# A fused decoder block on one core: key projection ahead of the query's, rope sum and query transposes ahead of the weights', and a few first and last steps in another order

## The chip, the cores and the metric

The kernel runs on one NeuronCore of a Trainium2 chip. The metric is the device time of one execution in microseconds (us). It is compiled once and launched once; all inputs lie in HBM in the layouts that the host code at the end of the file prepares, and the output is written back to HBM.

## The reference, cut to what matters

One decoder block over 8 sequences (B) of 256 tokens (T) with 256 features (D), in float32: gated slot attention, a retention over a second input, and a feed-forward network, each followed by a residual and a layer norm.

```
x = layernorm(x + attn(x))                     # gated slot attention, 4 heads, 64 slots
    q, k = swish(x Wq), swish(x Wk);  v = x Wv;  f = logsigmoid(x Wf) / 8;  s = 1 - exp(f)
    hk = hk * exp(f) + k s^T;  p = softmax(q hk / 8);  hv = hv * exp(f) + s v^T;  o = p hv
    attn = (o * rsqrt(mean(o^2) + eps) * g) Wo
x = layernorm(x + xattn(x, ctx))               # retention, 16 heads of 16
    q, k, v = x RQ, ctx RK, ctx RV;  q, k rotated (rope) and scaled by position
    ret = (q k^T * decay mask) v;  normalised per head;  gate = silu(x GW + GB)
    xattn = (ret * gate) OW + OB
x = layernorm(x + gelu(x W1 + b1) W2 + b2)     # 256 -> 1024 -> 256
```

## The kernel before

Each sequence is two chunks of 128 tokens, which the kernel handles at once as tiles of 128 x 512. The recurrence over tokens is replaced by matrices within a chunk and a carried state between the two. Every large product is computed in three passes: both operands are split into an upper part of reduced precision and the rest (`h` and `l` at the end of a name), and upper x upper, upper x lower and lower x upper are summed in PSUM. A projection (`project`, L484, and `p_qk`, L380) is therefore 12 matmuls of 128x128 by 128x256.

The work on a sequence is cut into stages, and the stages of up to four sequences are interleaved in one `step(p, a, b, c)`: projections of sequence `p`, attention of `a`, retention of `b`, normalisation and output of the retention of `c`. The steps are `step(2, 1, 0, None)`, then a loop for i = 3 to 7 of `step(i, i-1, i-2, i-3)`, then `step(None, 7, 6, 5)`. Before the first stands a hand-written start (projections of sequence 0, the eight forget gates `forget(n)`, attention of sequence 0), after the last a hand-written end in which the rest of the last sequence's retention is interleaved with the first 512-row tile of the feed-forward network; three more such tiles follow.

Nothing plans the order at run time: each of the five engines has its own list of instructions, written out in the blocks `tensor` (L333), `scalar` (L825, ACT), `vector` (L1184, DVE), `gpsimd` (L1598, POOL) and `sync` (L269, all DMAs), and they meet at semaphores only. Each engine works its list strictly in order, so a wait holds back all that stands behind it on that engine.

What the change touches:

- Bank 6 of PSUM receives the query projection (`p_qk(p, 6, Wq2, s_qp)`, L728), bank 5 the key projection (L729). ACT takes the tanh of half of each (`p_tanh`, L869) into the one tile `th`, DVE makes `qTs` and `kTs` of it (`p_swish`, L1202; semaphores `s_q`, `s_k`). ACT may overwrite `th` only when DVE has used it. Before, the order is query and then key; the query's gating stands behind `a_normed` on DVE, the key's behind `split_bank(onT, ...)`. Bank 5 is next written by the output projection of attention, `a_project` (L495), which waits for `s_onT` and `s_k`; bank 6 by the retention's value projection `b_v` (L516), which waits for `s_q`. `a_scores` (L400) needs both.
- SP's `load_rows` (L309) reloads `xTp` once `s_kp` says that the key projection, the last reader, is done; the load of W2 (L320) likewise.
- In the middle of a step PE runs `a_state`, `b_state`, `a_paT` (4 transposes of the decayed softmax weights `pa` into bank 3), `b_qxT` (4 transposes of the rotated query `qx` into bank 1), then `b_project`, `b_scores`, `a_weights`. ACT copies bank 3 to `paT` (L935) and then bank 1 to `qxP` (two copies) and `qxT` (L974 to L982). `b_scores` (L554) waits for `qxP` and `qxT`. DVE makes `pa` in `a_decayed` (L1274, called after `rope_q`) and `qx` in `b_rope_sum` (L1317), in this order, and then `rgTl` by `split_bank(rgT, ...)`, for which `b_project` waits.
- POOL has two waits whose data it does not need for the operation behind them: `f_kept` waits until DVE has shifted the logits, and the split of `xTp` waits for `s_qx`, the rope sum (L1677 to L1684).
- In the start: `a_paT(0)`, `a_state(0)`, `a_weights(0)`, `forget(6)`, and `a_onT(0)`, `a_decay(1)` on PE; `p_tanh(0, 6, ...)`, `p_v(0)` on ACT. In the end: `ffn_down(0, 1)`, 12 matmuls, behind `b_state(7)` on PE, and `b_rgT(6)` after it.

Of the kernel before, what the change touches and what calls it, by code (L numbers as in the profile page):

```python
# [21 lines left out]
B, T, D = 8, 256, 256  # L22
# [14 lines left out]
def decoder_kernel(nc, x_tok, x_feat, c_feat, wq, wk, wv, wf, gcol, wo, rq, rk, rv, gw, gb, ow, ob,  # L37
# [230 lines left out]
    with block:  # L268
        @block.sync  # L269
        def _(sp):  # L270
# [38 lines left out]
            def load_rows(i):  # L309
                sp.wait_ge(s_kp, i)  # L310
                sp.dma_start(xTp[:], x_feat[i]).then_inc(s_xTp, 16)
                sp.wait_ge(s_x1, NC * (i - 1))
                sp.dma_start(xres[:], x_tok[i - 1]).then_inc(s_xres, 16)
                sp.wait_ge(s_bvp, i - 1)
                sp.dma_start(cT[:], c_feat[i - 1]).then_inc(s_cT, 16)

            with sp.Fori(2, B) as i:
                load_rows(i)
            sp.wait_ge(s_kp, B)
            sp.dma_start(W2[:], w2).then_inc(s_w_down, 16)  # L320
            sp.wait_ge(s_x1, NC * (B - 1))
# [12 lines left out]
        def _(pe):  # L334
# [208 lines left out]
            def b_qxT(i, b=1):  # L543
                pe.wait_ge(s_kxT, i + 1)
                transposes(bank[b], qx, s_qx, i + 1, s_qxTp)
# [128 lines left out]
            def step(p, a, b, c):  # L674
# [21 lines left out]
                if b is not None:  # L696
                    b_state(b)
                if a is not None:
                    a_paT(a)
                if b is not None:  # L700
                    b_qxT(b)
                if c is not None:
# [22 lines left out]
                if late:  # L725
                    b_k(a, 5)
                if p is not None:
                    p_qk(p, 6, Wq2, s_qp)  # L728
                    p_qk(p, 5, Wk2, s_kp)  # L729
                if b is not None:  # L730
# [25 lines left out]
            forget(4)  # L756
            forget(5)
            a_paT(0)
            a_state(0)
            a_weights(0)  # L760
            forget(6)
            p_v(1)
            a_out(0)
            p_qk(1, 6, Wq2, s_qp)
            p_qk(1, 5, Wk2, s_kp)
            b_k(0)
            a_onT(0)
            a_decay(1)
            forget(7)
# [10 lines left out]
            ffn_up(0, 3)  # L780
            b_x1T(i)
            b_q(i)
            b_gate(i)
            b_state(i)
            ffn_down(0, 1)
            b_rgT(i - 1)
# [39 lines left out]
        def _(act):  # L826
# [202 lines left out]
            def split_down_weights(n):  # L1029
                act.wait_ge(s_w_down, 16)  # L1030
                act.wait_ge(s_k, B)
                split_upper(W2h[n][:], W2[:, 4 * n:4 * n + 4, :], s_wh)

# [3 lines left out]
            def step(p, a, b, c, second=False):  # L1037
# [24 lines left out]
                if a is not None:  # L1062
                    a_state(a)
                    a_paT(a)
                if b is not None:
                    b_qxT(b)
                    b_gate(b)
# [21 lines left out]
                if p is not None:  # L1089
                    p_tanh(p, 6, s_qp, s_thq, s_k, p)  # L1090
                if late:
# [3 lines left out]
                if p is not None:  # L1095
                    p_tanh(p, 5, s_kp, s_thk, s_q, p + 1)
                if a is not None:
# [6 lines left out]
            exp_table()  # L1104
            f_split(0)
            p_tanh(0, 6, s_qp, s_thq, s_k, 0)
            p_v(0)
            act.wait_ge(s_kp, 1)
# [76 lines left out]
        def _(dve):  # L1185
# [225 lines left out]
            def step(p, a, b, c, second=False):  # L1411
# [15 lines left out]
                if b is not None:  # L1427
                    rope_q(b)
                if a is not None:
                    a_decayed(a)  # L1430
                if b is not None:
                    b_rope_sum(b, s_qcs, qx, qc, qs, s_qx)
                if c is not None:
# [32 lines left out]
                if p is not None:  # L1466
                    p_swish(p, 6, s_thq, qTs, s_q)
                if b is not None and not late:
# [9 lines left out]
                if p is not None:  # L1478
                    p_swish(p, 5, s_thk, kTs, s_k)
                if late:  # L1480
# [343 lines left out]
```

## Time and profile before

| | us |
|---|---|
| median of 3 runs (386.44 to 387.94) | 387.74 |
| the profiled execution | 385.79 |
| its span, first to last instruction | 384.0 |
| PE busy (matmuls) | 368.9 (96%) |
| DVE busy | 290.7 (76%) |
| ACT busy | 220.7 (57%) |
| POOL busy | 159.7 (42%) |
| granted clock of TensorE, mean | 0.996 |

The span is what one profiled execution took between its first and last instruction; the device time of the same execution is 1.8 us longer. Busy is the time in which an engine had an instruction in work, and the shares are averages over the start, the loop and the end. Matmuls overlap in the pipeline and their ends are modelled, so a busy PE may still start its matmuls later than it could. `work_a`, `work_b` and `work_c` in the rows are large tiles that hold many smaller ones one after another; the line number tells which is meant.

### The profile page before, as it was taken

How to read it: one execution, taken by the hardware profiler on the slowest of the kernel's cores; microseconds unless marked ns; L12 is line 12 of the kernel's file. 1: busy time of each engine (PE TensorE's matmuls, PEld its weight loads, DVE VectorE, ACT ScalarE, POOL GpSimd, SP SyncE). 2: the span in 40 equal slices, each digit the busy share in tenths (PEclk: the TensorE clock that was granted, in tenths of full speed). 3: DMA queues.
4: the chain of work that ended last, by engine and by line, in shares of the span. 5: the costliest groups of instructions: out<-in, count | busy, mean ns of one | idle time of the engine just before them, and what ended most of it. 6: DMA issues, size and time to landing. Idle time of an engine off the chain costs nothing.

```text
span 384.0 us, 8922 instructions
## 1 busy us (share of the span) xinstructions
PE 368.9 (96%) x3382; PEld 332.6 (87%) x3382; DVE 290.7 (76%) x569; ACT 220.7 (57%) x399; POOL 159.7 (42%) x137
## 2 busy tenths in 40 slices
PE   8999998999999999999999999999899999999994
PEld 7889896898899899899888988988697889989893
DVE  4686898799689969878977986898676477483645
ACT  5998579556457455564744645674555355473640
POOL 1024122755464475447446536535442083240303
PEclk9999999999999999999999999999999999999998
DMA  7756110010001001001000103100000001000011
GB/s 244 226 172 251 28 56 2 29 55 2 4 27 53 0 27 55 0 27 55 0 0 27 55 0 109 58 2 2 0 3 2 0 2 55 3 34 22 1 56 55
DMA packets 9320, 17.25 MB, mean 45 GB/s; under 512 B 1360, under 2 KB 3792, under 8 KB 8912
## 3 DMA queue, kind: packets, MB, share of 16 engines
q1 hardware_dynamic: 9296, 16.92, 13.4%
q8 instruction: 16, 0.26, 0.3%
q14 instruction: 8, 0.07, 0.1%
HBM read 14.82 MB, written 2.10 MB: 44 GB/s over the span
## 4 chain that ended last, share of the span: by engine, by line
PE 79%; ACT 8%; DVE 6%; issue 4%; POOL 2%; DMA 1%; POOLq 0%; DVEq 0%; SPq 0%; ACTq 0%
PE bank L487 17%; PE bank L640 11%; PE bank L647 10%; PE bank L427 7%; PE bank L572 5%; PE bank L589 4%; PE bank L384 4%; PE bank L478 3%; PE bank L345 2%; PE bank L441 2%; PE bank L444 2%; PE bank L442 2%; PE bank L460 2%; PE bank L417 2%; PE bank L408 1%
## 5 line engine op out<-in xcount | busy, mean ns | idle before, releaser
L1634 POOL TENSOR_TENSOR rr<-rvar,Half 128x24 f32<-128x24 f32 x8 | 33.4, 4173 | 20.2 <-DVE rvar L1345 20.2
L1148 ACT ACTIVATE hid<-bank,B 128x512 f32<-128x512 f32 x32 | 22.0, 687 | 30.1 <-PE bank L640 29.7
L1338 DVE TENSOR_TENSOR work_c<-bank,Mask 128x512 f32<-128x512 f32 x48 | 30.3, 684 | 9.8 <-PE bank L572 9.8
L647 PE MATMUL bank<-W2h,hidh 128*128 128x256 f32 x128 | 36.4, 284 | 0.1
L647 PE MATMUL bank<-W2h,hidl 128*128 128x256 f32 x128 | 35.9, 280 | 0.0
L647 PE MATMUL bank<-W2l,hidh 128*128 128x256 f32 x128 | 35.8, 279 | 0.0
L1190 DVE TENSOR_TENSOR hidl<-hid,hidh 128x512 fp32r<-128x512 f32 x32 | 22.6, 719 | 17.1 <-ACT hidh L1150 16.9
L640 PE MATMUL bank<-x2Th,W1h 128*128 128x512 f32 x64 | 25.8, 403 | 0.0
L910 ACT ACTIVATE x<-x1b,nmB,rsB 128x256 f32<-128x256 f32 x16 | 8.7, 593 | 29.4 <-POOL nmB L1621 29.4
L647 PEld LDWEIGHTS bank<-W2h,hidh 128*128 128x128 f32 x128 | 24.0, 188 | 1.8 <-issue 0.9
L640 PE MATMUL bank<-x2Th,W1l 128*128 128x512 f32 x64 | 25.2, 394 | 0.0
L640 PE MATMUL bank<-x2Tl,W1h 128*128 128x512 f32 x64 | 25.2, 393 | 0.0
L647 PEld LDWEIGHTS bank<-W2l,hidh 128*128 128x128 f32 x128 | 24.0, 188 | 0.7
L647 PEld LDWEIGHTS bank<-W2h,hidl 128*128 128x128 f32 x128 | 24.0, 188 | 0.0
L1609 POOL TENSOR_TENSOR cTl<-cT,cTh 128x512 fp32r<-128x512 f32 x8 | 10.3, 1282 | 28.3 <-ACT cTh L830 28.3
L1614 POOL TENSOR_TENSOR rn<-rn,Half 128x8 f32<-128x8 f32 x8 | 14.6, 1820 | 16.2 <-DVE rn L1293 16.2
L1150 ACT ACTIVATE hidh<-hid 128x512 fp32r<-128x512 f32 x32 | 20.2, 633 | 1.0
L572 PE MATMUL bank<-work_c 32*128 32x256 f32 x256 | 19.4, 399 | 1.4 <-ACT qxT L981 0.8
L487 PE MATMUL bank<-RQGh,x1Th 128*128 128x256 f32 x64 | 19.1, 299 | 1.4 <-DVE x1Tl L1190 1.4
L1618 POOL TENSOR_TENSOR rsB<-rsB,Half 128x2 f32<-128x2 f32 x8 | 6.0, 754 | 32.6 <-DVE rsB L1237 32.6
L589 PE MATMUL bank<-work_c,work_b 128*32 128x128 f32 x384 | 18.2, 276 | 0.9 <-DVE work_b L1338 0.8
L487 PE MATMUL bank<-RKVh,cTh 128*128 128x256 f32 x64 | 18.8, 294 | 0.0
(242 smaller groups left out, 1320.6 us busy)
## 6 DMA issues: line engine op xcount, KB each, us to landing
work_c<-in_x_feat SPq DMA_DIRECT2D x8, 256.0 KB, 3.2
cT<-in_c_feat SPq DMA_DIRECT2D x8, 256.0 KB, 2.9
xres<-in_x_tok SPq DMA_DIRECT2D x8, 256.0 KB, 2.7
W<-in_w SPq DMA_DIRECT2D x2, 1024.0 KB, 6.3
xTp<-in_x_feat SPq DMA_DIRECT2D x7, 256.0 KB, 2.6
out_rows<-xo SPq DMA_DIRECT2D x3, 512.0 KB, 2.6
work_b<-in_rope SPq DMA_DIRECT2D x1, 1024.0 KB, 5.6
out_rows<-xo SPq DMA_DIRECT2D x4, 128.0 KB, 1.9
```

What stands on the lines that cost most here:

```text
L384: last = mm(bank[b][:, g * T:(g + 1) * T], w_part[:, kk, g * P:(g + 1) * P], x_part[:, kk, :], start=m == 0, stop=m == 3 * KK - 1)
L427: last = tr(dst[:, o:o + P], src[:, i:i + P], Ident[:])
L487: last = mm(dst[:, c * D:(c + 1) * D], x_part[:, kk, c * P:(c + 1) * P], w_part[:, kk, n * D:(n + 1) * D], start=m == 0, stop=m == 3 * KK - 1)
L572: last = mm(bank[banks[n % len(banks)]][:, g * T:(g + 1) * T], kxT[r, g, c, :], qxP[r, g, c, :, :], start=True, stop=True)
L589: last = mm(bank[7][32 * j:32 * j + 32, c * D + g * P:c * D + (g + 1) * P], Vp[:, c, 8 * g + 2 * j + par, :], Sb[n % RS][:, (2 * g + par) ...
L640: last = mm(bank[up_bank(n, f)].rearrange("p (r t) -> p r t", r=2), w[:, kk, f * P:(f + 1) * P], x[:, :, kk * T:(kk + 1) * T], start=m == ...
L647: last = mm(down_out(n, t), h[:, f % HR, t * P:(t + 1) * P], w, start=f == 0 and m == 0 and (t % 2 == 0 or not whole), stop=f == NF - 1 an ...
L1148: activation(hid[:, f % HR, :], bank[up_bank(n, f)][:], ACT.Gelu, bias=B1[:, f:f + 1]).then_inc(s_h, 1)
L1150: activation(hidh[:, f % HR, :], hid[:, f % HR, :], ACT.Copy).then_inc(s_hh, 1)
L1190: v.tensor_tensor(dst, src, upper.bitcast(F32), ALU.subtract).then_inc(done, 1)
L1338: v.tensor_tensor(quarters(Sb[n % RS], 4), quarters(bank[banks[n % len(banks)]][:], 4), causal_four, ALU.mult).then_inc(s_Sb, 1)
L1634: g.tensor_tensor(rr[:, 0:EARLY], rvar[:, 0:EARLY], Half[:, 0:EARLY], ALU.pow).then_inc(s_rr, 1)
```

## The change

Apart from waits no instruction is added or dropped; instructions change places in the lists of PE, ACT and DVE, and SP and ACT get the additional waits that the new order needs.

```diff
--- before.py
+++ after.py
@@ -308,6 +308,7 @@
 
             def load_rows(i):
                 sp.wait_ge(s_kp, i)
+                sp.wait_ge(s_qp, i)
                 sp.dma_start(xTp[:], x_feat[i]).then_inc(s_xTp, 16)
                 sp.wait_ge(s_x1, NC * (i - 1))
                 sp.dma_start(xres[:], x_tok[i - 1]).then_inc(s_xres, 16)
@@ -317,6 +318,7 @@
             with sp.Fori(2, B) as i:
                 load_rows(i)
             sp.wait_ge(s_kp, B)
+            sp.wait_ge(s_qp, B)
             sp.dma_start(W2[:], w2).then_inc(s_w_down, 16)
             sp.wait_ge(s_x1, NC * (B - 1))
             sp.dma_start(xres[:], x_tok[B - 1]).then_inc(s_xres, 16)
@@ -695,10 +697,10 @@
                     a_state(a)
                 if b is not None:
                     b_state(b)
+                if b is not None:
+                    b_qxT(b)
                 if a is not None:
                     a_paT(a)
-                if b is not None:
-                    b_qxT(b)
                 if c is not None:
                     b_project(c)
                 elif p is not None:
@@ -725,8 +727,8 @@
                 if late:
                     b_k(a, 5)
                 if p is not None:
+                    p_qk(p, 5, Wk2, s_kp)
                     p_qk(p, 6, Wq2, s_qp)
-                    p_qk(p, 5, Wk2, s_kp)
                 if b is not None:
                     b_retT(b, 4)
                 if late:
@@ -755,17 +757,17 @@
             a_logits(0, 1)
             forget(4)
             forget(5)
+            a_state(0)
             a_paT(0)
-            a_state(0)
+            forget(6)
             a_weights(0)
-            forget(6)
             p_v(1)
             a_out(0)
             p_qk(1, 6, Wq2, s_qp)
             p_qk(1, 5, Wk2, s_kp)
             b_k(0)
+            a_decay(1)
             a_onT(0)
-            a_decay(1)
             forget(7)
             a_project(0)
             step(2, 1, 0, None)
@@ -779,10 +781,10 @@
             ffn_down(0, 0)
             ffn_up(0, 3)
             b_x1T(i)
+            ffn_down(0, 1)
             b_q(i)
             b_gate(i)
             b_state(i)
-            ffn_down(0, 1)
             b_rgT(i - 1)
             b_qxT(i, 5)
             ffn_up(0, 4)
@@ -1029,6 +1031,7 @@
             def split_down_weights(n):
                 act.wait_ge(s_w_down, 16)
                 act.wait_ge(s_k, B)
+                act.wait_ge(s_q, B)
                 split_upper(W2h[n][:], W2[:, 4 * n:4 * n + 4, :], s_wh)
 
             def gelu_table():
@@ -1061,9 +1064,11 @@
                     b_rgT(c)
                 if a is not None:
                     a_state(a)
+                if b is not None:
+                    b_qxT(b)
+                if a is not None:
                     a_paT(a)
                 if b is not None:
-                    b_qxT(b)
                     b_gate(b)
                 if a is not None:
                     split_c(a)
@@ -1087,13 +1092,13 @@
                 if b is not None:
                     b_retT(b)
                 if p is not None:
-                    p_tanh(p, 6, s_qp, s_thq, s_k, p)
+                    p_tanh(p, 5, s_kp, s_thk, s_q, p)
                 if late:
                     b_v(a, 0)
                 if b is not None:
                     b_square(b, 4)
                 if p is not None:
-                    p_tanh(p, 5, s_kp, s_thk, s_q, p + 1)
+                    p_tanh(p, 6, s_qp, s_thq, s_k, p + 1)
                 if a is not None:
                     a_onT(a)
                 if p is not None:
@@ -1103,8 +1108,8 @@
             act.wait_ge(s_Vp0, 1)
             exp_table()
             f_split(0)
+            p_v(0)
             p_tanh(0, 6, s_qp, s_thq, s_k, 0)
-            p_v(0)
             act.wait_ge(s_kp, 1)
             activation(th0[:], bank[5][:], ACT.Tanh, scale=0.5).then_inc(s_thk, 1)
             a_gates(0)
@@ -1426,10 +1431,10 @@
                     a_softmax(a)
                 if b is not None:
                     rope_q(b)
+                if b is not None:
+                    b_rope_sum(b, s_qcs, qx, qc, qs, s_qx)
                 if a is not None:
                     a_decayed(a)
-                if b is not None:
-                    b_rope_sum(b, s_qcs, qx, qc, qs, s_qx)
                 if c is not None:
                     split_bank(rgT, 4, s_rgTh, c, s_rgT)
                 if b is not None:
@@ -1464,7 +1469,7 @@
                 if a is not None:
                     a_normed(a)
                 if p is not None:
-                    p_swish(p, 6, s_thq, qTs, s_q)
+                    p_swish(p, 5, s_thk, kTs, s_k)
                 if b is not None and not late:
                     b_norm(b)
                 if late:
@@ -1476,7 +1481,7 @@
                     lower(0, 0)
                     a_residual(a, 7)
                 if p is not None:
-                    p_swish(p, 5, s_thk, kTs, s_k)
+                    p_swish(p, 6, s_thq, qTs, s_q)
                 if late:
                     b_norm(b)
                 if p is not None:
```

## Rows read from the trace of the kernel before

**Rows 1.** Waits of PE over the span: us in total, times, longest
```profile
PE bank L487 <- DVE kTs L1205: 1.6, 6, 0.3
PE bank L487 <- DVE x1Tl L1190: 1.4, 1, 1.4
...
PE bank L572 <- ACT qxT L981: 0.8, 2, 0.5
```

**Rows 2.** Timeline of PE: start, us, line, tiles, shapes, count, [idle before <- releaser]
```profile
139.83 0.28 PE L487 MATMUL bank<-RKVl,cTh 128*128 128x256 f32 x1
139.95 0.28 PE L487 MATMUL bank<-RKVh,cTl 128*128 128x256 f32 x1
140.51 0.36 PE L487 MATMUL bank<-Woh,onTh 128*128 128x256 f32 x1 [0.28 <-DVE kTs L1205]
```

**Rows 3.** Timeline of DVE, same stretch
```profile
139.08 0.69 DVE L1190 TENSOR_TENSOR onTl<-bank,onTh 128x512 fp32r<-128x512 f32 x1
139.69 0.68 DVE L1205 SCALAR_TENSOR_TENSOR kTs<-th,bank 128x512 f32<-128x512 f32 x1
...
142.29 0.69 DVE L1303 TENSOR_TENSOR xres<-xres,bank 128x512 f32<-128x512 f32 x1 [0.99 <-PE bank L487]
```

**Rows 4.** Timeline of PE, end of `b_project` and start of `b_scores`
```profile
155.93 0.28 PE L487 MATMUL bank<-OWh,rgTl 128*128 128x256 f32 x1
156.32 0.50 PE L572 MATMUL bank<-work_c 32*128 32x256 f32 x4
```

**Rows 5.** Timeline of ACT, the copies of the two transposes
```profile
154.09 0.60 ACT L937 ACTIVATE work_a<-bank 128x512 f32<-128x512 f32 x1 [0.33 <-PE bank L427]
154.64 1.27 ACT L978 ACTIVATE work_c<-bank,Parity 128x512 f32<-128x512 f32 x2
155.79 0.39 ACT L981 ACTIVATE qxT<-bank 128x256 f32<-128x256 f32 x1
```

**Rows 6.** Timeline of DVE: `a_decayed`, rope sum, `rgTl`
```profile
152.30 0.97 DVE L1276 SCALAR_TENSOR_TENSOR work_a<-work_a 128x512 f32<-128x512 f32 x1
153.19 0.68 DVE L1319 TENSOR_TENSOR work_c<-work_c 128x512 f32<-128x512 f32 x1
153.79 0.68 DVE L1190 TENSOR_TENSOR rgTl<-bank,rgTh 128x512 fp32r<-128x512 f32 x1
```

**Rows 7.** Timeline of POOL: `f_kept`, split of `xTp`
```profile
151.42 1.30 POOL L1649 TENSOR_TENSOR f_all<-f_all,e_all  x1 [1.86 <-DVE work_a L1272]
154.07 1.29 POOL L1609 TENSOR_TENSOR xTpl<-xTp,xTph 128x512 fp32r<-128x512 f32 x1 [1.35 <-DVE work_c L1319]
```

**Rows 8.** Timelines of POOL and DVE, first step
```profile
49.27 1.27 POOL L1609 TENSOR_TENSOR xTpl<-xTp,xTph 128x512 fp32r<-128x512 f32 x1
...
49.40 1.68 DVE L1319 TENSOR_TENSOR work_c<-work_c 128x512 f32<-128x512 f32 x1
```

**Rows 9.** Timeline of PE, first step, `b_scores`
```profile
58.79 1.15 PE L572 MATMUL bank<-work_c 32*128 32x256 f32 x16 [0.53 <-ACT qxT L981]
```

**Rows 10.** Timeline of DVE, first step, masks of the scores
```profile
59.93 1.89 DVE L1338 TENSOR_TENSOR work_c<-bank,Mask 128x512 f32<-128x512 f32 x3 [0.34 <-PE bank L572]
```

**Rows 11.** Timeline of PE in the start: `a_onT(0)`, `forget(7)`
```profile
39.59 0.66 PE L427 MATMUL bank<-Ident,work_a 128*128 128x128 f32 x4 [0.50 <-DVE work_a L1298]
...
41.02 1.89 PE L345 MATMUL bank<-W,work_c 128*128 128x256 f32 x8
```

**Rows 12.** Timeline of DVE in the start: `a_residual(0)`
```profile
44.85 0.69 DVE L1303 TENSOR_TENSOR xres<-xres,bank 128x512 f32<-128x512 f32 x1 [0.53 <-issue]
```

**Rows 13.** Timeline of PE in the end: `b_q(7)`, `b_rgT(6)`
```profile
278.66 0.39 PE L487 MATMUL bank<-RQGh,x1Th 128*128 128x256 f32 x1 [1.41 <-DVE x1Tl L1190]
...
283.50 0.66 PE L427 MATMUL bank<-Ident,rnm 128*128 128x128 f32 x4
```

**Rows 14.** Timeline of POOL in the end: `b_gated(6)`
```profile
282.15 1.30 POOL L1641 TENSOR_TENSOR rnm<-rnm,gt 128x512 f32<-128x512 f32 x1 [0.80 <-DVE rnm L1350]
```

**Rows 15.** One loop step: PE, PEld, DVE, ACT, POOL busy, clock, DMA, GB/s
```profile
140.51:173.14 32.63, 32.23 (x342) 29.52 (x343) 27.34 (x55) 17.94 (x36) 17.47 (x15) 1.00 0.07 24
```

## The prediction

> **What bounds the kernel now.** I read the page's busy shares first: TensorE is busy 96% of the span and runs at its upper clock level (granted clock 0.996), so the matmuls themselves are the bulk and only the gaps between them can be won or lost. Then the waits of PE: the whole list adds up to few microseconds, and three of its entries lie at places that the diff touches. The output projection waits for the key's gating six times, 0.3 us at the longest; the query and gate projection of the last sequence waits once for 1.4 us; the banded scores wait for `qxT` [rows 1]. Then the timelines of one loop step on every engine (139 to 157 us), because PE's matmuls are pipelined with modelled ends: starts there show stalls that the waits list leaves out. Last the start and the end, which are written out by hand. All prices come from one execution, 385.79 us long; the three timed runs have a median of 387.74, so I work out a difference and take it off both.
>
> **The output projection of attention (`a_project`, bank 5).** Matmuls of one kind start 0.12 apart. The last of `b_k` starts at 139.95, so `a_project` could start at 140.07; it starts at 140.51 [rows 2]. It waits for `s_k`, since its bank 5 still holds the key until `kTs` is written (139.69 + 0.68 = 140.37), and for `s_onT` (139.08 + 0.69 = 139.77) [rows 3]. The diff gives bank 5's projection, tanh and gating the earlier places and bank 6's the later ones; counts and shapes stay (12 matmuls, one tanh, one gating each). So `s_k` comes 3 us ahead and `qTs` gets the slot that ends at 140.37. What is late next is `onTl`: 139.77, and `kTs` to PE took 140.51 - 140.37 = 0.14, so 139.91, ahead of 140.07. `a_scores` needs `qTs`, but stands 12 matmuls later; bank 6 is next written by `b_v`, later still. Gain 0.44 for each of six places. Bounds: 0.28, the idle in the row, and 0.51 with the slow start that a stalled matmul shows in its 0.36 against 0.28. Does the gain last? What follows is `a_residual` on DVE, which idled 0.99 before it [rows 3], so DVE can begin 0.44 sooner and everything hung on it (layer norm, masks, `x1T`, softmax) moves along. 6 x 0.44 = 2.6.
>
> SP now waits for both projections before it reloads `xTp`, but they still end together at the same matmul, so its queue is not later. Cost nothing.
>
> **The query's transposes ahead of the weights'.** PE swaps two groups of 4 transposes, ACT moves its three copies out of bank 1 ahead of the one out of bank 3, and DVE does the rope sum ahead of `a_decayed`. Nothing is added. In the loop ACT runs weights 154.09, `qxP` 154.64, `qxT` 155.79 to 156.18 [rows 5], and `b_scores` starts at 156.32 while the projection ahead of it issued its last matmul at 155.93 [rows 4]: 0.39 instead of 0.12. With a change of tile shape a step costs up to about 0.09 more (my estimate from the 0.12 and this gap), so the natural start is about 156.14 and 0.18 can be won; the bounds are 0 and 0.27. After the swap `qxT` ends 0.55 sooner, at 155.63, so it no longer counts. The weights' copy then ends by 156.2, and `a_weights` follows 16 matmuls after `b_scores`: covered. `b_project` stays tied to `rgTl`, the third DVE instruction of [rows 6], whose place does not change. 5 loop steps x 0.18 = 0.9.
>
> The step written out ahead of the loop (sequence 0 in `b`) shows the same wait as 0.53 [rows 9]. There DVE is the next limit: it idles only 0.34 between its split of W1 and the first mask [rows 10]. I take 0.34. In the last step the rest of the 0.8 [rows 1], 0.27, meets a DVE queue without a hole and a transpose that waits for layer norm: 0, bound 0.27.
>
> **The lock between DVE and POOL.** `a_decayed` takes 0.97 instead of 0.68 because POOL's `f_kept` started at 151.42 and ran to 152.72, and both read and write SBUF only [rows 6, 7]. The rope sum at [rows 8] shows the size: beside two POOL operations in a row it took 1.68. In the changed order the rope sum stands at 152.30 and pays those 0.29, `a_decayed` follows at 153.19: the same sum. But POOL's `xTpl` waits for the rope sum, and comes 0.89 sooner: 0.20 after its end (153.87 to 154.07 before), so at about 153.47 instead of 154.07. That is inside `a_decayed` (153.19 to 153.87) where before it fell beside `rgTl`, which reads PSUM. DVE starts 0.28 ahead of it, so I let POOL wait and cost this at nothing; `xTpl` is needed only by `p_v`, behind `b_scores` and `a_weights`.
> The Trainium skill, page "SBUF — State Buffer", section "SBUF: two separate sides": the pair of ports is an exclusive lock, whoever starts first has it for the whole instruction and the other blocks. By that rule, which [rows 8] agrees with, my order of starts gives no loss, and the reverse order gives the third rival below.
>
> **Start.** `a_state` ahead of `a_paT` fills a stall with 4 matmuls, `forget(6)` ahead of `a_weights` another, `a_decay(1)` ahead of `a_onT` the 0.50 at 39.59 [rows 11]. From 39.59 to `forget(7)` at 41.02 lie the transposes and the decay, 1.43; with the decay moved ahead, about 1.0 of it is gone for PE if PE comes early enough, and 0 to 0.5 if not. The next work of the chain, though, is DVE's: `onTl`, gains, the split of RQG, `forget(7)` and then `a_residual` at 44.85, all on the heels of one another with a single hole of 0.53 [rows 12]. So PE's gain is cut to between 0 and 0.5; if the transposes come late, it is as low as -0.4. I take 0.2, near the lower end as the hole has no releaser and may stay.
>
> **End.** `ffn_down(0, 1)` moves ahead of `b_q`, whose stall is 1.41, with 12 matmuls x 0.12 = 1.4 of work: it fits exactly. But behind it `b_rgT` waits for `rg` from POOL: 282.15 + 1.30 = 283.45, and PE starts it at 283.50, directly after the 12 matmuls of today [rows 13, 14]. That POOL chain (two powers, `rnm`, gating) starts from ACT and DVE work that the diff leaves alone. So the 1.4 reappear as a stall ahead of `b_rgT`: gain 0, bounds 0 and 1.4.
>
> **Sum.** 2.6 + 0.9 + 0.34 + 0.2 = 4.0. Profiled execution 381.8, median 383.7. Own bounds: 6 x 0.28 = 1.7 (nothing from the rest) to 6 x 0.51 + 5 x 0.27 + 0.53 + 0.5 = 5.4, that is 386.0 to 382.3.
>
> **Rivals.**
> 1. *The stall only moves.* DVE or another engine holds the step at its 32.63 us: the earlier `a_project` finds `onTl` or the dense DVE run between `x1Tl` and `rgTl`. For it: DVE is 84% busy in a loop step, 27.34 of 32.63 [rows 15]. Against it: the 0.99 before `a_residual`. Gain then at most 5 x 0.18 + 0.34 = 1.2, or 386.5: within 0.5% of before.
> 2. *The end pays in full*: the POOL chain moves along with PE by something I missed. 4.0 + 1.4 = 5.4, or 382.3. Against it: its releasers lie ahead of the moved matmuls.
> 3. *Slower: POOL takes the lock ahead of `a_decayed`.* Place: DVE between the rope sum and `rgTl` in each of 5 loop steps. `xTpl` at 153.47 for 1.29 ends at 154.76; `a_decayed` after `f_kept` ended 0.55 behind POOL's end (153.27 against 152.72), so now at 155.31 instead of 153.87; `rgTl` and `b_project` are 1.4 later. 5 x 1.4 = 7.0 of loss against the 3.1 that do not hang on `b_scores`: 3.9 slower, 391.6. It turns slower once a step is delayed by over 0.6. For it: both ask within 0.3 us. Against it: DVE issues back to back, and in [rows 8] it was the back-to-back engine that kept the lock.
>
> **How the numbers follow.** Forecast 0.58, rival 1 0.20, rival 2 0.10, rival 3 0.12. A measurement of this kernel can't tell less than about 0.5%, 1.9 us, from no change. Faster by more: the forecast and rival 2, 0.68 (the forecast's lower bound, 1.7, lies just inside the 0.5%, and the little that falls there is made up by rival 1 on a good day). Within: rival 1 and rival 3 at its smallest delays, 0.21. Slower: the rest of rival 3, 0.11. The range is 381.9 (rival 2 and some spread of the runs, which lie 1.5 apart) to 388.0, so that most of rival 3 is left out. Forecast alone: 382.3 to 386.0.
>
> **What would show it.** The waits of PE lose the entry for `kTs`, and none for `qTs` comes. A loop step is 32.0 instead of 32.63. `b_scores` starts 0.2 after the last matmul of `b_project`. Rope sum 0.97 and `a_decayed` 0.68, with `xTpl` lengthened or later on POOL; an `a_decayed` of over 2 us would be rival 3. At the end a stall of about 1.5 before `b_rgT` in place of the 1.4 before `b_q`. A step still at 32.6 would make the prediction wrong.

## The result, and the profile after

| | before | after |
|---|---|---|
| median of the timed runs, us | 386.29 (6 runs, 385.64 to 387.94) | 381.07 (6 runs, 380.67 to 381.23) |
| the profiled execution, us | 385.79 | 381.07 |
| its span, us | 384.0 | 379.2 |
| PE busy, us (share) | 368.9 (96%) | 367.8 (97%) |
| granted clock of TensorE, mean | 0.996 | 0.998 |

The changed kernel is faster: ratio 0.9853, 95% interval 0.9829 to 0.9877. The direction was forecast. The time, 381.07, lies 2.6 below the forecast of 383.7 and 0.8 below the range's low end of 381.9. The profiled executions differ by 4.72, where the sum said 4.0. Medians here and below leave out two disturbed executions, one of 716.69 us of the kernel before and one of 1023.99 us of the kernel with the end's edit alone.

Waits of PE in the changed kernel (what was waited for; us in total, times, longest), the four largest. No line for `qTs`, `kTs` or `qxT` is in the view; the entries of [rows 1] are gone. In the place of `x1Tl` stands POOL's `rnm`.

```profile
PE bank L429 <- POOL rnm L1646: 1.5, 2, 1.3
PE bank L353 <- DVE Eps L1214: 1.2, 1, 1.2
PE bank L591 <- DVE work_b L1343: 1.0, 1, 1.0
PE bank L443 <- issue: 0.7, 1, 0.7
```

One loop step of the changed kernel, from `a_project` to `a_project` (length; busy us of PE, PEld, DVE, ACT, POOL; clock; DMA; GB/s).

```profile
137.83:169.75 31.92, 31.92 (x344) 29.39 (x343) 27.35 (x55) 17.87 (x37) 17.69 (x15) 1.00 0.08 25
```

It is 31.92 instead of 32.63 [rows 15], 0.71 less, and PE's busy time fills it; the other engines' busy times are those of before within 0.3.

Timeline of PE in the changed kernel: end of `b_k` and start of `a_project`; end of `b_project` and start of `b_scores`; `b_rgT` in the end.

```profile
137.71 0.28 PE L489 MATMUL bank<-RKVh,cTl 128*128 128x256 f32 x1
137.83 0.28 PE L489 MATMUL bank<-Woh,onTh 128*128 128x256 f32 x1
...
153.17 0.27 PE L489 MATMUL bank<-OWh,rgTl 128*128 128x256 f32 x1
153.38 0.50 PE L574 MATMUL bank<-work_c 32*128 32x256 f32 x4
...
278.74 0.66 PE L429 MATMUL bank<-Ident,rnm 128*128 128x128 f32 x4 [1.29 <-POOL rnm L1646]
```

`a_project` starts 0.12 behind the matmul ahead of it (0.56 in [rows 2]) and its first matmul is 0.28 long, not 0.36; `b_scores` starts 0.21 behind (0.39 in [rows 4]).

Timeline of DVE in the changed kernel: the start; around `a_project`; rope sum, `a_decayed` and `rgTl`.

```profile
43.67 0.69 DVE L1204 TENSOR_SCALAR f_all<-bank 128x512 f32<-128x512 f32 x1
44.28 0.68 DVE L1308 TENSOR_TENSOR xres<-xres,bank 128x512 f32<-128x512 f32 x1
...
136.84 0.69 DVE L1195 TENSOR_TENSOR onTl<-bank,onTh 128x512 fp32r<-128x512 f32 x1
137.45 0.68 DVE L1210 SCALAR_TENSOR_TENSOR qTs<-th,bank 128x512 f32<-128x512 f32 x1
...
139.54 0.69 DVE L1308 TENSOR_TENSOR xres<-xres,bank 128x512 f32<-128x512 f32 x1 [0.48 <-PE bank L489]
...
149.67 0.85 DVE L1324 TENSOR_TENSOR work_c<-work_c 128x512 f32<-128x512 f32 x1
150.44 0.68 DVE L1281 SCALAR_TENSOR_TENSOR work_a<-work_a 128x512 f32<-128x512 f32 x1
151.04 0.68 DVE L1195 TENSOR_TENSOR rgTl<-bank,rgTh 128x512 fp32r<-128x512 f32 x1
```

`qTs` has the slot that `kTs` had in [rows 3] and ends at 138.13, 0.30 after `a_project` has begun. `a_residual` at 44.28 stands directly behind the gating; the hole of 0.53 in [rows 12] is gone.

Timeline of POOL in the changed kernel: the split of `xTp` in the loop, `b_gated(6)` in the end.

```profile
150.73 1.54 POOL L1614 TENSOR_TENSOR xTpl<-xTp,xTph 128x512 fp32r<-128x512 f32 x1 [0.76 <-DVE work_c L1324]
...
277.42 1.26 POOL L1646 TENSOR_TENSOR rnm<-rnm,gt 128x512 f32<-128x512 f32 x1 [0.81 <-DVE rnm L1355]
```

The split began 0.29 after `a_decayed` and took 1.54 instead of 1.29: it is POOL that waited. The rope sum ahead of it took 0.85, where the forecast had 0.97. In the end `b_gated` runs until 278.68, and `b_rgT` starts at 278.74.

**Where the 4.72 came from.** Each instruction of PE and DVE was laid beside its counterpart in the kernel before. The shift is the difference of their start times; the table shows where it grew.

| stretch | shift gained | forecast |
|---|---|---|
| start, at `a_residual(0)` | 0.57 | 0.2 |
| first step, wait for `qxT` | 0.31 | 0.34 |
| first step, `a_project` | 0.43 | 0.44 |
| five loop steps, `b_scores` | 5 x 0.20 = 1.0 | 5 x 0.18 |
| five loop steps, `a_project` | 5 x 0.51 = 2.55 | 5 x 0.44 |
| last step and end | 0.21 won, 0.34 given back | 0 |
| sum | 4.73 | 4.0 |

### The profile page after: what moved, and what is told of

Same layout as the page of the kernel before. It is cut to its first block, busy times and chain, and to the rows that moved or that the text cites. A ratio compares the mean times of both kernels' runs of the same rounds, so it can differ in the third digit from the quotient of the medians.

```text
span 379.2 us, 8929 instructions
## 1 busy us (share of the span) xinstructions
PE 367.8 (97%) x3382; PEld 332.1 (88%) x3382; DVE 290.3 (77%) x569; ACT 220.0 (58%) x399; POOL 161.3 (43%) x137
## 4 chain that ended last, share of the span: by engine, by line
PE 78%; DVE 9%; ACT 5%; POOL 4%; issue 2%; DMA 1%; POOLq 0%; SPq 0%; DVEq 0%; ACTq 0%
PE bank L489 17%; PE bank L642 11%; PE bank L649 10%; PE bank L429 7%; PE bank L574 5%; PE bank L591 4%; PE bank L386 4%; PE bank L480 3%; PE bank L347 2%; PE bank L462 2%; PE bank L443 2%; PE bank L446 2%; PE bank L444 2%; PE bank L419 1%; PE bank L582 1%
```

## The experiments

Every kernel was compared with runs of the kernel before on the same chip: medians 385.8, 385.9 and 385.9 in the three groups of experiments. Gains inside a kernel are growths of the shift between two profiled executions. What the shift is already at the start, where a whole execution runs ahead or behind, is no part of them.

### Each part of the change alone

The key projection, its tanh and its gating ahead of the query's, with SP's and ACT's waits, and nothing else:

```diff
                 if p is not None:
-                    p_qk(p, 6, Wq2, s_qp)
                     p_qk(p, 5, Wk2, s_kp)
+                    p_qk(p, 6, Wq2, s_qp)
```

> The kernel before with one part of the change: key projection, tanh and gating ahead of the query's in every step, with the waits of SP and ACT that this needs. Theory: the gain of a step is the stall of the output projection, which the two traces set at 0.51 a loop step (b_scores to output projection: -1.52 to -2.03 and likewise in each step) and 0.43 in the first; so 5 x 0.51 + 0.43 = 3.0 us less in the span, and a loop step of 32.12. Rival: the parts need one another (without the earlier qxT the DVE chain between x1Tl and rgTl takes the gain back); then the step stays above 32.4 and the span falls by less than 1.5.

Measured: 382.83 us (382.45 to 383.11), ratio 0.9909, interval 0.9879 to 0.9939; span 380.9. The shift grows by 0.42 in the first step and 0.52 in each loop step, 3.0 in all; it stands at 3.10 in the end because this execution was 0.09 ahead from the start. That is two thirds of the change's gain, in the place where the forecast put it.

The rotated query's transposes, copies and rope sum ahead of the weights', alone:

```diff
+                if b is not None:
+                    b_qxT(b)
                 if a is not None:
                     a_paT(a)
-                if b is not None:
-                    b_qxT(b)
```

> The kernel before with one part: rope sum on DVE, query transposes on PE and their copies on ACT ahead of the weights'. Theory: 0.20 in each of five loop steps and 0.31 in the first step, 1.3 us less in the span, loop step 32.43; the split of xTp on POOL takes 1.54 instead of 1.29 because it asks while a_decayed holds the shared port. Rival: the gain of this part was only made possible by the earlier output projection; then the step stays at 32.63 and the span falls by 0.3 at most.

Measured: 384.82 us (384.15 to 386.0), ratio 0.9966, interval 0.9943 to 0.9989. The shift is 0.31 in the first step, 0.17 to 0.20 in each loop step, 1.39 at 262 us and 1.09 after the last step. Its profiled execution, 386.0, then lost 1.3 between 278 and 282, where the granted clock was 0.59 and 0.55. The unedited kernel does the same in some executions, as is shown below.

The start's edits alone:

```diff
+            a_state(0)
             a_paT(0)
-            a_state(0)
-            a_weights(0)
             forget(6)
+            a_weights(0)
...
+            a_decay(1)
             a_onT(0)
-            a_decay(1)
```

> The kernel before with one part: the start's new order (a_state, a_paT, forget(6), a_weights; a_decay(1) ahead of a_onT; the value's copy ahead of the query's tanh on ACT). Theory: a_residual(0) on DVE starts 0.57 sooner, as in the changed kernel, since its wait was for the exp of the last forget gate on ACT, which follows PE's forget(7); all of it reaches the end: span 0.55 less. Rival: the first step's DVE queue (a split of W1 beside POOL's splits) takes it up; then the start of b_scores of the first step is less than 0.2 sooner and the span the same.

Measured: 385.91 us (384.67 to 386.78), ratio 0.9989, interval 0.9966 to 1.0011: no difference in the timed runs. The profiled execution is 0.72 behind that of the kernel before from ACT's first forget gate on, long before the edited places, because TensorE's clock rose later (see the last experiment). These are DVE's rows around `a_residual(0)`:

```profile
44.37 0.68 DVE L1199 TENSOR_SCALAR f_all<-bank 128x512 f32<-128x512 f32 x1
44.97 0.68 DVE L1303 TENSOR_TENSOR xres<-xres,bank 128x512 f32<-128x512 f32 x1
```

The gating stands 0.73 later than before, `a_residual` only 0.12: the hole of 0.53 is closed, and the start's edits gain 0.6 against the execution's own beginning. All profiled executions agree: the hole is 0.52 or 0.53 in the six with the old start and gone in the eight with the new one. So it was a wait for something that PE's earlier work brings forward, although [rows 12] name no releaser. Which one isn't shown. Two fit: `a_project(0)`, and the exponential of the last forget gate on ACT, for which DVE waits just ahead (the expectation above named it). Both came 0.9 sooner in the changed kernel. In the six with the hole `a_residual` starts 0.80 behind the last matmul of `a_project(0)`, where in the loop that distance is 0.41, and 0.64 behind the end of the exponential. In the timed runs the gain can't be told from the spread with which executions begin.

The end's edit alone:

```diff
             b_x1T(i)
+            ffn_down(0, 1)
             b_q(i)
             b_gate(i)
             b_state(i)
-            ffn_down(0, 1)
```

> The kernel before with one part: ffn_down(0, 1) ahead of the last b_q. Theory: nothing; PE's stall of 1.4 before b_q becomes one of 1.3 before b_rgT, which waits for POOL's gating, and the span is within 0.1 of 384.0. Rival: 1.4 less.

Measured: 386.13 us (385.35 to 386.62, nine runs), ratio 0.9987, interval 0.9962 to 1.0012; span 384.0, and a shift of +0.07 from start to end. Waits of PE in it:

```profile
PE bank L487 <- DVE kTs L1205: 1.6, 6, 0.3
PE bank L427 <- POOL rnm L1641: 1.5, 2, 1.3
```

The 1.4 for `x1Tl` [rows 1] has become 1.3 for `rnm`, as forecast. In the profiled executions the parts alone give 3.0, 1.1, 0.6 and 0, which is 4.7 beside the 4.7 of all of them: they add up. The medians of the timed runs give 3.0, 1.0, a loss of 0.1 and a loss of 0.3, 3.6 in all beside 4.8 (385.8 to 381.07), so that the start's part rests on the traces.

### The wait put back

Is the key-first order good because of the one wait it removes, or for its order as such? In the changed kernel `a_project` was made to wait for the query's gating as well:

```diff
+                pe.wait_ge(s_q, rows(i + 2))
```

> The changed kernel, in which the output projection of attention (a_project) also waits for the query's gating (s_q), which it does not need; everything stays in the changed order. Theory: the whole gain of the key-first order is that this projection no longer waits for the second gating; so each of five loop steps is 0.51 longer again (32.43), the first step 0.43, and the span is 3.0 above the changed kernel's, 382.2. Rival: the order itself gives something (the tanh or the gating of one bank earlier, SP's later wait); then less than 2.5 of it comes back.

Measured: 384.48 us (383.8 to 384.69), ratio 0.9963, interval 0.9949 to 0.9977. Waits of PE in it:

```profile
PE bank L489 <- DVE qTs L1211: 1.6, 6, 0.3
```

The old entry is back under another name, six times, and costs 0.46 in the first step and 0.52 in each loop step, 3.05 in all: the whole gain of the projections' swap, so the order as such gives nothing. One such wait is listed with 0.28 and costs 0.52.

### The lock between DVE and POOL

Rival 3 was tried by bringing it about. In the changed kernel POOL's split of `xTp` waits for the rope's products instead of its sum, so that it asks for the ports while the sum is still being made:

```diff
-                        pool.wait_ge(s_qx, b + 1)
+                        pool.wait_ge(s_qcs, b + 1)
```

> The changed kernel, in which POOL's split of xTp waits for the two products of the query's rope (s_qcs) and no longer for their sum, so that it asks right behind f_kept, ahead of the rope sum. Theory (an exclusive lock, held for an instruction, and a POOL operation behind another keeps it, as in the step ahead of the loop): the rope sum waits for both POOL operations and takes about 2.1 instead of 0.85, a_decayed, rgTl and b_project are 1.2 later in each of five loop steps, and the span is 6 longer, 385. It would be what the third rival of the prediction priced at 1.4 a step. Rival: the two share the port; then the rope sum takes at most 1.1 and the span grows by less than 1.

Measured: 386.47 us (385.86 to 387.04), ratio 1.001, interval 0.9995 to 1.0026; against the changed kernel +1.08 in each loop step, 5.4 in all, which is more than the change's whole gain. Timeline of POOL and then of DVE in it:

```profile
150.67 1.30 POOL L1654 TENSOR_TENSOR f_all<-f_all,e_all  x1 [1.86 <-DVE work_a L1277]
151.93 1.72 POOL L1614 TENSOR_TENSOR xTpl<-xTp,xTph 128x512 fp32r<-128x512 f32 x1
...
151.66 0.85 DVE L1324 TENSOR_TENSOR work_c<-work_c 128x512 f32<-128x512 f32 x1
152.44 1.75 DVE L1281 SCALAR_TENSOR_TENSOR work_a<-work_a 128x512 f32<-128x512 f32 x1
154.12 0.68 DVE L1195 TENSOR_TENSOR rgTl<-bank,rgTh 128x512 fp32r<-128x512 f32 x1
```

The expectation was right in the loss and wrong in the place. It let the rope sum wait for both POOL operations and take 2.1; the sum took 0.85, behind the rest of `f_kept` alone, though POOL's split stood back to back behind that. POOL asks at 151.93 during the rope sum and waits. When the sum is done, DVE's next instruction stands right behind it, and yet POOL goes first: `a_decayed` takes 1.75 instead of 0.68. Here the ports went to whoever asked first, and being back to back gave neither engine a claim. So the price of rival 3 was about right (1.4 forecast, 1.08 measured). What keeps it out of the changed kernel is only that DVE asks first, at 150.44 against 150.73: 0.29 us. The Trainium skill, page "SBUF — State Buffer", section "SBUF: two separate sides", says that the pair of ports is an exclusive lock for a whole instruction, whoever starts first; both traces agree, with 1.75 here and with POOL's 1.54 in the changed kernel.

### What two of the waits left are worth

The wait for `rnm` comes first. In the changed kernel `b_norm` of the last step was taken earlier on DVE and POOL, ahead of the attention's `a_rstd(7)` on POOL. DVE's and POOL's lists:

```diff
                 if late:
+                    b_norm(b)
                     b_rope(a, bank[5], s_bkp, kc, ks, 1, s_kcs, s_kxTp, s_Stp)
...
-                if late:
-                    b_norm(b)
...
-                if late:
-                    a_rstd(a)
                 if b is not None:
                     b_norm(b)
+                if late:
+                    a_rstd(a)
```

> The changed kernel, in which, in the last step only, the variance of the retention (b_norm on DVE, its power on POOL) stands ahead of the next sequence's key rope on DVE and ahead of a_rstd on POOL, instead of behind a_residual. Theory: what holds b_rgT in the end is the POOL chain of two powers that starts at 270.57 behind a_residual's layer norm though its input is ready at 262.7; started at about 263.5, it is done before PE gets there, the stall of 1.29 before b_rgT goes, and the moved ffn_down(0, 1) now pays: span 1.2 to 1.5 less than 379.2, so 377.8. Rival: the stall goes on to the next wait (the rope sum for b_qxT, 0.25 behind, or rgTl), and less than 0.4 is won.

Measured: 379.95 us (379.41 to 381.2), ratio to before 0.9854, interval 0.9829 to 0.9879, on a chip on which the kernel of the next section, equal to the changed one in time, took 381.1. Against the changed kernel the earlier `b_norm` costs 0.2 by the last `a_project` and wins 1.6 at `b_rgT` and right behind it, 1.4 in all. It beats both kernels. Timelines of POOL and of PE in it:

```profile
276.62 1.30 POOL L1645 TENSOR_TENSOR rnm<-rnm,gt 128x512 f32<-128x512 f32 x1 [3.59 <-DVE rnm L1355]
...
277.66 0.61 PE L552 MATMUL bank<-vb,work_c 128*128 128x128 f32 x4
278.11 0.60 PE L429 MATMUL bank<-Ident,rnm 128*128 128x128 f32 x4
```

`b_rgT` follows the state's matmuls at once; POOL even has 3.59 idle ahead of `b_gated`.

The wait for the masked scores of the first step (`work_b`, 1.0) was tried by splitting half of W1 behind the masks on DVE instead of ahead of them (in the diff `second` tells the first step):

```diff
-                    split_up_weights(0)
...
+                if second:
+                    split_up_weights(0)
```

> The changed kernel, in which the first half of the split of W1 on DVE (1.22, in the step ahead of the loop) stands behind the masks of the first four score units and of the attention weights, where DVE idles 1.03, instead of ahead of them. Theory: PE's stall of 0.96 before b_sum goes; of it 0.3 to 0.9 reaches the end, as ACT's table load (to 65.85) holds the square of the attention output. Rival: nothing is won, because DVE only pays the 1.22 later.

Measured: 381.1 us (380.89 to 381.4), ratio 0.9883, interval 0.9866 to 0.9899, span 379.2 as the changed kernel. Timeline of DVE in it:

```profile
57.38 0.68 DVE L1195 TENSOR_TENSOR OWl<-OW,OWh 128x512 fp32r<-128x512 f32 x1
58.98 0.69 DVE L1343 TENSOR_TENSOR work_c<-bank,Mask 128x512 f32<-128x512 f32 x1 [0.92 <-PE bank L574]
```

Next to nothing is won. With the split away DVE idles 0.92 and starts the first mask 0.07 earlier, although this execution's scores started 0.07 later. So the split held the masks up by 0.14, not by the stall of 0.96, of which PE still has 0.82: the rest is the scores themselves, which come from PE no sooner. My reason for this run, that the stall was the split's, was wrong.

### The end's move with its cover gone

The forecast costed the end's move at nothing because of POOL's chain. With the chain early it should pay. The kernel with the earlier `b_norm` was run again, and beside it the same with the end's move undone:

> The changed kernel with the retention's normalisation taken earlier on DVE and GpSimd in the last step, once more, so that the next kernel is compared with it on the same chip. Both theories: 379.4 to 380.4 us, span 377.6 to 378.6; the last query and gate projection starts directly behind ffn_down(0, 1) and b_rgT directly behind the state's matmuls, without a stall.

Measured: 380.15 us (379.98 to 380.67), ratio 0.9851, interval 0.9823 to 0.9879, span 378.1; no stall at either place.

```diff
             b_x1T(i)
-            ffn_down(0, 1)
             b_q(i)
             b_gate(i)
             b_state(i)
+            ffn_down(0, 1)
```

> That kernel with ffn_down(0, 1) put back behind the state's matmuls, where it stood in the kernel before. Theory (moving it gained nothing only because b_rgT waited for GpSimd's chain; with that chain early the move pays in full): the stall of 1.4 us ahead of the last query projection is back, x1Tl being its releaser, nothing takes it up behind it, and the kernel is 1.2 to 1.4 us slower than the one with the move. Rival (the move is worth nothing anyway, another wait behind it takes the gain): within 0.3 us of it.

Measured: 382.2 us (381.21, 382.2, 382.2, 382.46), ratio 0.9893, interval 0.9862 to 0.9924: slower by 2.05 in the medians and by 2.9 in the profiled executions once both are counted from the same point of their start. Windows of 2 us, and the timeline of PE:

```profile
272.00:274.00 2.00, 0.59 (x6) 0.35 (x4) 0.69 (x1) 1.60 (x3) 0.02 (x1) 1.00 0.00 0
274.00:276.00 2.00, 2.00 (x12) 2.00 (x12) 1.29 (x2) 0.70 (x2) 0.39 (x1) 0.58 0.06 12
276.00:278.00 2.00, 2.00 (x12) 2.00 (x12) 1.72 (x3) 0.00 (x0) 0.90 (x1) 0.56 0.00 0
```

```profile
273.75 0.39 PE L489 MATMUL bank<-RQGh,x1Th 128*128 128x256 f32 x1 [1.41 <-DVE x1Tl L1195]
...
274.73 0.41 PE L489 MATMUL bank<-RQGh,x1Th 128*128 128x256 f32 x1
274.94 0.41 PE L489 MATMUL bank<-RQGl,x1Th 128*128 128x256 f32 x1
```

The theory held in its mechanism and was too small in its price. The stall of 1.41 is back and nothing behind it takes it up, as the rival would have had it. On top of it comes the clock. In the projection behind the stall TensorE's granted clock is 0.58 and 0.56 over 4 us, most of that time at the lower of its two levels, 1.2 GHz, and its matmuls start 0.21 apart instead of 0.12. That costs 1.3: from the first matmul of this projection to the first scores of the last sequence it is 11.52 in all four profiled executions with the old end in which the clock fell, this one among them, and 10.20 to 10.22 in the three in which it held. The stall is the other 1.6. The one run of 381.21, 1.06 above the kernel with the move, fits an execution in which the clock held; it was not profiled.

### Why the kernel before takes 385.7 in some runs and 387.7 in others

The kernel before was profiled twice more, unchanged.

> The kernel before, unchanged, for another profiled execution. Its executions fall in two groups, about 385.6 and 387.7 us, the upper with a mean granted clock of 0.991 to 0.995. Theory (in the upper group TensorE's clock falls to the lower level after the stall of 1.4 us near 278 us, as one execution of the kernel with the transposes' swap alone showed, at a cost of 1.3 us): an execution of the upper group has a granted clock of 0.5 to 0.6 over some 2 to 4 us there, and its matmuls 0.21 apart instead of 0.12. Rival (the upper group begins later, its first weights come later): the shift is there from the first matmuls on and the clock is 1.00 up to the last 10 us.

> The kernel before, unchanged, for a further profiled execution, with the same expectations: about two of three executions lie near 385.6 us, with a clock of 1.00 up to the last 10 us; one of three lies near 387.7, by the theory with a granted clock of 0.5 to 0.6 near 278 to 284 us, by the rival shifted from the first matmuls on.

Measured: 387.79 and 387.66 us, so both fell into the upper group. Windows over the last query projection, first in the execution of 385.79 from which the forecast was made, then in the one of 387.79:

```profile
278.00:280.00 2.00, 1.34 (x11) 1.34 (x12) 1.30 (x2) 1.59 (x3) 2.00 (x2) 1.00 0.00 0
280.00:282.00 2.00, 2.00 (x20) 2.00 (x19) 0.62 (x2) 0.00 (x0) 1.35 (x1) 1.00 0.03 8
282.00:284.00 2.00, 2.00 (x18) 1.81 (x16) 1.97 (x5) 0.00 (x0) 1.30 (x1) 1.00 0.01 4
```

```profile
278.00:280.00 2.00, 0.63 (x4) 0.63 (x5) 0.83 (x2) 1.97 (x4) 2.00 (x1) 0.94 0.00 0
280.00:282.00 2.00, 2.00 (x12) 2.00 (x11) 0.56 (x1) 0.31 (x1) 2.00 (x2) 0.50 0.04 8
282.00:284.00 2.00, 2.00 (x14) 2.00 (x14) 1.89 (x3) 0.00 (x0) 1.20 (x2) 0.70 0.01 4
```

In the same time 20 matmuls were started at the upper level and 12 at the lower. Timeline of PE in the execution of 387.79:

```profile
279.37 0.38 PE L487 MATMUL bank<-RQGh,x1Th 128*128 128x256 f32 x1 [1.41 <-DVE x1Tl L1190]
...
280.28 0.41 PE L487 MATMUL bank<-RQGh,x1Tl 128*128 128x256 f32 x1
280.49 0.41 PE L487 MATMUL bank<-RQGh,x1Th 128*128 128x256 f32 x1
```

Both explanations that were set against each other hold for a part. From the start on this execution is 0.62 late, 0.71 at the last query projection; behind that it is 2.01 late and stays so. The fall of the clock makes 1.30. The execution of 387.66 shows the same: 0.50, then 0.58, then 1.88, again 1.30. The mean granted clock of both, 0.995, hides this.

The 0.62 of the start is the clock's too, and not the first weights', which the rival had named. These are the first forget gate's eight matmuls in the execution of 385.79, in that of 387.79 and in the one with the projections' swap alone:

```profile
4.29 2.54 PE L345 MATMUL bank<-W,work_c 128*128 128x256 f32 x8 [0.16 <-DMA work_c<-in_x_feat]
```

```profile
4.36 3.12 PE L345 MATMUL bank<-W,work_c 128*128 128x256 f32 x8 [0.23 <-DMA work_c<-in_x_feat]
```

```profile
4.31 2.44 PE L347 MATMUL bank<-W,work_c 128*128 128x256 f32 x8 [0.18 <-DMA work_c<-in_x_feat]
```

They start 0.43 apart at first, at the lower level, and then 0.21 apart, from the moment at which the trace records the full granted clock: 5.46, 6.71 and 5.27. Over all fourteen profiled executions this moment lies between 4.68 and 6.86, and the shift of all that follows on ACT grows with it by about half (0.62 for 1.25, 0.51 for 1.02). It doesn't follow the first query weights: ACT began their split at 5.28, 5.85 and 5.77 in the three above, and the third ran 0.09 ahead of the first; in the kernel with the earlier `b_norm` it began at 5.25, and that execution ran 0.6 behind.

What the order of the end has to do with the fall: of the seven profiled executions with the old order of the end (before, its two repetitions, the parts alone but the end's, and the one that undoes the move) four have the drop, each directly behind the stall ahead of `b_q`; of the seven with the new order none has it, though five of them stall 1.3 ahead of `b_rgT`. The timed runs of one chip point the same way: with the end's move alone none of nine lies above 386.62, without any edit nine of 26 lie at 387.59 or more. A reason that fits, not tested by itself, is that 12 matmuls now stand in the stretch in which PE has little to do. Why one execution of the same program drops and another does not stays open. The time of the stall, counted from the span's start, doesn't tell them apart: the last `b_x1T` began at 271.67, 275.50, 277.18 and 277.30 where the clock fell, and at 273.49, 276.59 and 276.75 where it did not.

## Why the prediction was right or wrong

Two steps failed. The level, last below, makes 1.95 of the miss, and of the sum's 0.7 the start's term is short by 0.37 and that of `a_project` by 0.34.

**`a_project`: mechanism right, size at the bound.** Forecast 0.44 for each of six, measured 0.43 once and 0.51 five times. The difference is the slow restart of a stalled matmul (0.36 against 0.28), which the forecast had put into its upper bound (0.51) and not into its value. It also goes, so the six places give 2.98 instead of 2.6.

**`b_scores`: right.** 0.20 instead of 0.18 in the loop, 0.31 instead of 0.34 in the first step. In the last step 0.21 was won as well, where the forecast said 0, and 0.34 was given back at 258.4 us of the changed kernel, at the four transposes of `x`, which wait for the layer norm's result from ACT.

**Start: a step failed, 0.2 for 0.57.** The step "the hole has no releaser and may stay" read the missing releaser in [rows 12] as a fixed cost. It was a wait for work that hangs on PE, for `a_project(0)` or for the last forget gate's exponential. PE came 0.87 sooner there, and DVE's hole of 0.53 closed completely; DVE's own queue is the limit, as the forecast said. The value belonged at the bound of 0.5, and even that is a little small.

**End: right, and incomplete.** 0 as forecast, `b_rgT` waits 1.3, and with POOL's chain out of the way the move is worth about 1.6, and 1.3 more in executions in which the clock would fall. What the forecast didn't see is the clock behind the old stall.

**Lock: right outcome, wrong reason.** No loss came. But the forecast took from [rows 8] that the engine that works back to back keeps the ports, and the experiment shows that the order of asking decides. [Rows 8] had it as well: POOL's split starts at 49.27 and the rope sum at 49.40, and POOL's operation ahead of the split had ended at 49.31, so the sum waited for one POOL operation and not for two. With the forecast's own times (153.19 against 153.47) this gives the same answer here; had POOL asked during the rope sum, it would have given the opposite one.

**Rivals.** The step did not stay at its length (rival 1): DVE's idle 0.99 ahead of `a_residual` went to 0.48, and no other wait took the gain. The end did not pay (rival 2). The lock was missed by 0.29 us (rival 3).

**The level: the larger part of the miss.** Of the 2.6 between 383.7 and 381.07 the sum of terms makes 0.7. The other 1.95 is the step "I work out a difference and take it off both": the median of 387.74 came from three runs of which two were of the upper group, the profiled execution from the lower. Seventeen of the 55 executions of the kernel before lie in the upper group. No run of the changed kernel lies so far above the others, its six are within 0.6, and in none of the profiled executions with the new order of the end did the clock fall. So the profiled execution was the better anchor: 385.79 - 4.0 = 381.8, and with the bound for its low end, 385.79 - 5.4 = 380.4, the range would have held the time. The row that warned stood in the table: median and profiled execution 1.95 apart, where the runs lay at 386.44, 387.74 and 387.94. I noted the difference and didn't ask where it came from.

## What to carry to other kernels

Read a stall on TensorE as start minus the start that was possible, restart included: the waits view listed 0.28 for a stall that costs 0.52, six times over. Where timed runs of one program fall into two groups, find out in which of them the profile lies before a difference is taken off the median, and look at the granted clock just behind the longest stall; an order that puts work into such a gap may spare the fall of the clock behind it, 1.3 us here in the executions that had it. When two engines share a lock, compare the moments at which they ask: an early wait of POOL's cost 5.4 us here, and 0.29 us of order was all that kept it away.

## What was not expected of the hardware

- The ports of DVE and POOL went in the order of asking: an instruction of POOL's that asked during a DVE instruction went ahead of the next, back-to-back one, which took 1.75 instead of 0.68.
- TensorE's clock fell to the lower level behind a stall of 1.41 in some executions of a program and not in others. It cost 1.30 in both executions of the kernel before in which it fell, with matmuls 0.21 apart, and 1.3 in the kernel with the transposes' swap. The Trainium skill, page "TensorE: Matmul & The Clock Gate", section "What's actually happening", says that the array's clock is halved when it is idle and that this is a choice of two levels. The granted clock of 0.50 from 280 to 282 agrees with the levels; PE was not idle throughout, though: in the kernel with the end's move undone it was busy 0.59 of the 2 us ahead of the drop, in 272 to 274.
- At the start TensorE's clock rose to the upper level at 4.68 in one execution and at 6.86 in another, at the same place of the program, and everything behind moved along by about half the difference (0.62 for 1.25 in the execution of 387.79).
